# Cross-attention and RWKV layer: first piece in three transfers, new queue order, norm and bonus work moved

## The chip, the cores and the metric

The kernel runs as one program on 8 cores of one Trainium2 chip. Each core takes one of the eight batch entries and all of the weights, and the cores do not exchange data. The metric is the device time of the slowest core in microseconds (us). The span of a core runs from its first to its last instruction.

## What is computed

Two layers follow one another. Per core there are T = 100 tokens `x` and 361 context rows `ctx`, both of width C = 512. The first layer is a cross-attention block with a small MLP, the second one layer of an RWKV network (token shift, a recurrence over the tokens and a squared-ReLU channel mix). Everything is float32.

```
# layer 1 (x is the token block, ctx the 361 context rows)
h = concat([ctx, x]); q = x @ q_w + q_b                # 16 heads of 32
k, v = split(h @ kv_w + kv_b)                          # 461 keys and values
attn = softmax(where(mask, q @ k.T / 32, -inf)) @ v
y = rmsnorm(attn @ out_w + out_b + x, postnorm_w)
x1 = gelu(y @ mlp_w1 + mlp_b1) @ mlp_w2 + mlp_b2 + x
# layer 2
xa = layernorm(x1); sx = shift(xa) - xa                # shift: the token before
m = tanh((xa + sx * maa_x) @ maa_w1) @ maa_w2          # five mixes w, k, v, r, g
xf = xa + sx * (maa_f + m_f)                           # for each f of the five
w = exp(-exp(time_decay + tanh(xw @ decay_w1) @ decay_w2))
r, k, v, g = xr @ Wr.T, xk @ Wk.T, xv @ Wv.T, silu(xg @ Wg.T)
for each token: out = r . (faaaa * k v + s);  s = k v + w * s
x2 = x1 + (groupnorm(out) * g) @ Wo.T
xc = layernorm(x2); sxc = shift(xc) - xc
result = x2 + sigmoid((xc + sxc * fmaa_r) @ fWr.T) * (square(relu((xc + sxc * fmaa_k) @ fWk.T)) @ fWv.T)
```

## The kernel before

Activations lie transposed, 128 channels to a partition block and the tokens along the row, so C is four blocks (`KT` = 4, index k or m). Each engine has one program written by hand, and the engines meet through semaphores. On an engine the order of the code is the order of execution.

**Precision.** The larger products are taken from operands that are split into a rounded part (`_hi`) and the rest (`_lo`), so that one product becomes three matmuls, `hi*lo`, `lo*hi` and `hi*hi` (`split_product`, L385 to L387). The splitting is the work of the other engines. ScalarE rounds h (`h_hi`, L839), the keys (L848) and the queries (L851). VectorE rounds k_w (L1061) and v_w (L1070) and takes the rests of h (L1063), k_w (L1065), the keys (`kT_lo`, L1075) and the queries (`q_lo`, L1079). GpSimd takes the rest of v_w (`v_w_lo`, L1355).

**The front.** All loads are issued by SyncE on one queue in the order of the code (L347 to L379). First come four pieces `hk` (128x1024, 512 KB each), in which block k of h (its first 512 columns, padded) and block k of k_w (512 columns) lie side by side. Then follow a few vectors, the two halves of v_w, the two halves of q_w, the mask, v's bias and the weights of the MLP. TensorE begins with 12 matmuls on zeroed data (`keep_warm`, L392), then the key products by block k (L400): 4 with `h_hi` and `k_w_hi`, 4 with `h_lo`, 4 with `k_w_lo`. Next are the q products (L418, which wait for the q_w half), the scores of heads 0 to 3 (`scores(0)`, L445), the first value product (`values(0)`, which waits for all four `v_w_lo`), `scores(1)` and the second value product. VectorE's order is: the splitting of h and k_w, the four roundings of v_w, `kT_lo` x4, `q_lo` x4, the mask (`mask_add`, L1084), then the softmax rows (L1095). A matmul with 116 columns belongs to `values(0)`, the first with 115 to `values(1)`.

**The norms.** `layer_norm` on ScalarE (L923 to L939) computes the reciprocal deviation, loads the function table for what follows (L929) and then takes the four shares of a token's own part (L938) from the transposed activations in PSUM, which TensorE's `turn_normed` (L536) puts there. VectorE adds the part of the token before (`shifted`, L1221) and, for the first token, the part of the state (L1223). In the first norm the tiles `xe` (the normalised activations themselves) are written by ScalarE (L946, blocks 0 and 1) and VectorE (L1229, blocks 2 and 3). TensorE fills the time ahead of `turn_normed(0)` with 7 matmuls on the identity (L584). The mixes follow (`mix_first` L596, tanh L950, `mix_products` L606). In the second norm the channel mix follows (`fWk` products at L812, relu and square at L1051 and L1053, sigmoid at L1055).

**The scan.** The recurrence is done as a scan along the tokens (L1269) for each of 16 states and each half of the channels. Before a scan, VectorE forms k v (`outer`, L1260) from v spread over the partitions by TensorE (L677). After it the product with r is taken by GpSimd (`times_r`, L1391) or VectorE, and TensorE collects (L692). The bonus product r k (L1276) is VectorE's, as is the rest of v (`v_lo`, L1252, from the copy `v32` in SBUF). ScalarE keeps r, k and v out of PSUM (`value_kept` L970 and L971, `r_kept` L1004). GpSimd also forms the gate mix (L1397, L1399), which the L621 projection `project` of the gate needs.

## Time and profile before

| | us |
|---|---|
| three runs | 145.98, 148.26, 162.78 (median 148.26) |
| profiled execution | 146.89 |
| its spans, core 0 to 7 | 143.5, 143.3, 142.7, 143.7, 144.9, 142.8, 143.5, 142.7 |
| TensorE, share of the span of core 4 | 94% |
| VectorE, ScalarE, GpSimd | 68%, 53%, 28% |
| moved by DMA | 25.4 MB, mean 175 GB/s over the span |

The profile shows core 4, the slowest, unless another core is named. A timeline row gives the start, the busy time of the row's group, the engine, the line, the operation with output and inputs, the count, and in brackets the idle time of the engine ahead of it and what ended it. A row of windows gives the length of the stretch, then busy time and instructions of TensorE, its weight loads, VectorE, ScalarE and GpSimd, then the granted clock as a share of 2.4 GHz, the DMA engines' busy share and GB/s. In the waits a row names the engine, what it works on, its line, and behind the arrow what ended the wait.

### The profile page before, as it was taken

What the parts mean: (1) busy time and instruction counts of PE and PEld (TensorE: products, weight loads), DVE (VectorE), ACT (ScalarE), POOL (GpSimd) and SP (SyncE); (2) the same over time, 40 slices, a digit from 0 to 9 for tenths busy, and PEclk for the clock granted to TensorE, in tenths of its full rate; (3) what the DMA queues carried; (4) which work ended last, traced back from release to release, by engine and by line L of the source; (5) the groups of instructions that cost most, each with busy time, mean ns of one, the idle gap of its engine ahead of it and who ended that gap; (6) DMA issues with size and microseconds to landing.
All of it is one profiled execution on the core that took longest, in us unless ns stands there. A gap on an engine that the chain in (4) does not pass through costs nothing.

```text
span 144.9 us, 2946 instructions; the slowest of 8 cores (142.7 to 144.9 us)
## 1 busy us (share of the span) xinstructions
PE 135.8 (94%) x1112; PEld 116.4 (80%) x1112; DVE 98.5 (68%) x271; ACT 76.7 (53%) x198; POOL 40.5 (28%) x69
## 2 busy tenths in 40 slices
PE   7599999999999999999997988999989999999991
PEld 7488897678789899889975978999987467898890
DVE  0188768877865364779776469699999973267722
ACT  3125373768563228989873881503599703039510
POOL 2000860002100006000001000259799699920000
PEclk9959999999999999999999999999999999999998
DMA  3999999999999989999999900000000000000002
GB/s 115 192 270 318 302 304 320 308 244 318 339 326 330 349 246 258 330 314 353 330 330 351 362 9 7 0 0 0 7 2 0 0 5 0 0 0 0 5 0 57
DMA packets 6324, 25.37 MB, mean 175 GB/s; under 512 B 690, under 2 KB 1246, under 8 KB 5158
## 3 DMA queue, kind: packets, MB, share of 16 engines
q1 hardware_dynamic: 6310, 25.18, 55.0%
q8 instruction: 9, 0.15, 0.5%
q14 instruction: 5, 0.04, 0.1%
HBM read 24.97 MB, written 0.20 MB: 174 GB/s over the span
## 4 chain that ended last, share of the span: by engine, by line
PE 90%; DMA 4%; DVE 2%; issue 1%; ACT 1%; POOL 0%; DVEq 0%; ACTq 0%
PE PS L555 10%; PE PS L621 9%; PE PS L400 8%; PE PS L385 7%; PE PS L386 6%; PE PS L387 6%; PE PS L677 5%; PE PS L463 5%; PE PS L392 4%; DMA arena<-in_hk 4%; PE PS L812 3%; PE PS L700 3%; PE PS L501 3%; PE PS L418 2%; PE PS L797 2%; PE PS L692 2%
## 5 line engine op out<-in xcount | busy, mean ns | idle before, releaser
L1391 POOL TENSOR_TENSOR arena<-arena 128x200 f32<-128x200 f32 (+1 forms) x27 | 17.3, 666 | 7.0 <-ACT arena L1004 4.2
L1269 DVE TENSOR_TENSOR_SCAN arena<-PS,arena 128x200 f32<-128x200 f32 (+1 forms) x28 | 17.3, 618 | 0.0
L555 PEld LDWEIGHTS PS<-arena 128*128 128x128 f32 x128 | 16.1, 191 | 1.3
L555 PE MATMUL PS<-arena 128*128 128x100 f32 x128 | 16.3, 274 | 0.0
L621 PE MATMUL PS<-arena 128*128 128x100 f32 x112 | 14.6, 275 | 0.4 <-issue 0.4
L621 PEld LDWEIGHTS PS<-arena 128*128 128x128 f32 x112 | 13.5, 192 | 0.6 <-issue 0.6
L857 ACT ACTIVATE arena<-arena 100x461 f32<-100x461 f32 x16 | 10.7, 672 | 5.6 <-DVE arena L1095 5.6
L392 PE MATMUL PS<-arena 128*128 128x128 f32 x86 | 12.7, 303 | 1.0 <-POOL arena L1346 1.0
L392 PEld LDWEIGHTS PS<-arena 128*128 128x128 f32 x86 | 12.0, 216 | 1.3 <-POOL arena L1346 1.0
L1179 DVE TENSOR_TENSOR down_w_lo<-arena,down_w_hi 128x512 fp32r<-128x512 f32 x16 | 10.9, 689 | 1.0 <-ACT down_w_hi L909 0.5
L1260 DVE TENSOR_TENSOR arena<-PS,arena 128x198 f32<-128x198 f32 (+1 forms) x28 | 10.3, 370 | 1.1 <-PE PS L677 1.0
L1095 DVE CUSTOM_DVE_ANT_0 arena<-PS,arena 100x461 f32<-100x461 f32 x16 | 9.4, 634 | 0.4
L1355 POOL TENSOR_TENSOR v_w_lo<-arena,v_w_hi 128x512 fp32r<-128x512 f32 x4 | 5.5, 1406 | 13.7 <-DVE v_w_hi L1070 13.7
L909 ACT CAST down_w_hi<-arena 128x512 fp32r<-128x512 f32 x15 | 9.2, 617 | 0.0
L677 PE MATMUL PS<-v_values_lo,pick 128*128 128x200 f32 (+1 forms) x28 | 9.2, 344 | 0.0
L463 PEld LDWEIGHTS PS<-arena 100*115 100x115 f32 (+1 forms) x64 | 7.0, 170 | 1.1 <-issue 0.7
L463 PE MATMUL PS<-arena 100*115 100x100 f32 (+1 forms) x64 | 7.7, 263 | 0.0
L677 PE MATMUL PS<-v_values_hi,pick 128*128 128x200 f32 (+1 forms) x28 | 7.6, 284 | 0.0
L385 PE MATMUL PS<-down_w_hi,hidden_lo 128*100 128x512 f32 x16 | 7.0, 436 | 0.0
L913 ACT ACTIVATE arena<-arena 128x100 f32<-128x100 f32 x16 | 6.0, 376 | 1.5 <-DVE arena L1190 1.5
L839 ACT CAST h_hi<-arena 128x462 fp32r<-128x462 f32 x4 | 2.3, 578 | 8.4 <-DMA arena<-in_hk 8.4
L400 PE MATMUL PS<-h_hi,k_w_hi 128*128 128x462 f32 x16 | 4.8, 428 | 2.1 <-ACT h_hi L839 2.1
(192 smaller groups left out, 315.1 us busy)
## 6 DMA issues: line engine op xcount, KB each, us to landing
arena<-in_up_w SPq DMA_DIRECT2D x8, 512.0 KB, 15.2
arena<-in_down_w SPq DMA_DIRECT2D x8, 512.0 KB, 17.4
arena<-in_hk SPq DMA_DIRECT2D x4, 512.0 KB, 8.2
arena<-in_v_w SPq DMA_DIRECT2D x2, 512.0 KB, 11.6
arena<-in_q_w SPq DMA_DIRECT2D x2, 512.0 KB, 13.4
arena<-in_out_w SPq DMA_DIRECT2D x1, 1024.0 KB, 9.3
arena<-in_Wv SPq DMA_DIRECT2D x1, 1024.0 KB, 9.5
arena<-in_Wk SPq DMA_DIRECT2D x1, 1024.0 KB, 12.9
```

What stands on the lines that cost most here:

```text
L385: pe.matmul(out, left[1], right[0], start=start, stop=False)
L392: pe.matmul(PS[:, b, 0:P], w, w, start=True, stop=True)
L400: mm = pe.matmul(PS[:, K_BANKS + m, 0:KW], k_w[part_w][:, k, m * P:(m + 1) * P], h2[part_h][:, k, :], start=(k == 0 and part_w == 0 and pa ...
L463: mm = pe.transpose(PS[0:KSZ[kt], KT_BANKS[kt], j * T:(j + 1) * T], probs[g][0:T, j, KOFF[kt]:KOFF[kt] + KSZ[kt]], ident[0:T, 0:T])
L555: mm = pe.matmul(PS[:, UP_BANKS[j % len(UP_BANKS)], 0:T], up_w[:, j, k, :], normed[:, k, :], start=(k == 0), stop=(k == KT - 1))
L621: mm = pe.matmul(PS[:, PROJ_BANK[f], m * T:(m + 1) * T], l1_w[name][:, k, m * P:(m + 1) * P], xf[f][:, k, :], start=(k == 0), stop=(k == K ...
L677: mm = pe.matmul(PS[:, VB_BANKS[n % len(VB_BANKS)], ms.start * T:ms.stop * T], pick[:, t, :], flat(v2[part][:, ms, :]), start=(part == 1), ...
L857: act.activation(probs[g][0:T, j, :], S[0:T, hd % 4, :], ACT.Exp, scale=-1.0, bias=neg_max[0:T, hd:hd + 1], accum_out=row_sum[0:T, hd:hd + ...
L1179: dve.tensor_tensor(lo, down_w[:, k, :], hi.bitcast(F32), ALU.subtract).then_inc(down_lo, 1)
L1260: dve.tensor_tensor(Z[:, t, ms, 1:T], bank(VB_BANKS[n % len(VB_BANKS)])[:, ms, 0:T - 1], k32[:, ms, 0:T - 1], ALU.mult).then_inc(a_done, 1)
L1269: dve.tensor_tensor_scan(z, decay_of(half), z, 0.0, ALU.mult, ALU.add).then_inc(scan_done, 1)
L1391: pool.tensor_tensor(Z[:, t, ms, :], Z[:, t, ms, :], r32[:, ms, :], ALU.mult).then_inc(p_pool, 1)
```

## The change

1. **First piece.** `hk`'s block 0 is sent in three transfers: h's columns (`h_first`, 128x512) and k_w's columns in two halves (`k_w_first`, 128x256 each), each half of k_w with its own semaphore. TensorE waits for the half that a key matmul reads, and VectorE rounds block 0 of k_w in two operations.
2. **Queue order.** v_w, v_w, q_w, q_w, mask becomes q_w, v_w, q_w, mask, v_w.
3. **v_w's rounding** moves on VectorE: half 0 between the second and the third `kT_lo`, half 1 between the second and the third `q_lo`. `values(0)` waits for `v_w_lo` block by block.
4. **Norms.** The table loads go behind the shares (first norm) and behind the last square (second norm). All four `xe` tiles are VectorE's. TensorE's fill ahead of `turn_normed(0)` is 5 matmuls, not 7. The additions for the first token (12 in all) go from VectorE to GpSimd.
5. **Scan region.** `v_lo` reads v from PSUM, and TensorE waits for it rather than for the copy ahead of its next projections into that bank. The two bonus products go from VectorE to GpSimd, each ahead of `times_r` of its half, and read the copy of r.
6. A few semaphores are merged.

```diff
-            for k in range(KT):
-                sp.dma_start(hk[:, k, :], piece("hk", k)).then_inc(hk_in[k], 16)
+            sp.dma_start(hk[:, 0, 0:HK - C], d["h_first"]).then_inc(hk_in[0], 16)
+            for n in range(2):
+                sp.dma_start(hk[:, 0, HK - C + n * HC:HK - C + (n + 1) * HC], piece("k_w_first", n)).then_inc(kw_in[n], 16)
+            for k in range(1, KT):
+                sp.dma_start(hk[:, k, :], piece("hk", k - 1)).then_inc(hk_in[k], 16)
             sp.dma_start(consts[:, 0:EARLY], d["consts"][:, 0:EARLY]).then_inc(c_in, 16)
-            for n in range(2):
+
+            def q_piece(n):
+                sp.dma_start(q_w[:, 2 * n:2 * n + 2, :, :].rearrange("p m k c -> p (m k c)"), piece("q_w", n)).then_inc(q_in[n], 16)
+
+            def v_piece(n):
                 sp.dma_start(flat(v_w_in[:, 2 * n:2 * n + 2, :]), piece("v_w", n)).then_inc(v_in[n], 16)
-            for n in range(2):
-                sp.dma_start(q_w[:, 2 * n:2 * n + 2, :, :].rearrange("p m k c -> p (m k c)"), piece("q_w", n)).then_inc(q_in[n], 16)
+
+            q_piece(0)
+            v_piece(0)
+            q_piece(1)
             sp.dma_start(mask_in[0:T, :].bitcast(I32), d["mask"].to_broadcast([T, NCTX])).then_inc(m_in, 16)
+            v_piece(1)
             sp.dma_start(v_bias, d["v_b"].to_broadcast([P, C])).then_inc(vb_in, 16)
...
+                    if part_w == 0 and part_h == 0 and (k == 0 or m == 0):
+                        pe.wait_ge(kw_hi, m // 2 + 1 if k == 0 else k + 2)
...
             def values(kt):
                 if kt == 0:
-                    pe.wait_ge(vw_lo, KT)
 
                     pe.wait_ge(q_split, 2)
                 if kt >= 2:
                     pe.wait_ge(v_out, kt - 1)
                 for k in range(KT):
+                    if kt == 0:
+                        pe.wait_ge(vw_lo, k + 1)
                     mm = split_product(PS[0:KSZ[kt], V_BANKS[kt], :], [x[:, k, KOFF[kt]:KOFF[kt] + KSZ[kt]] for x in h2],
                                        [w[:, k, :] for w in v_w], k == 0, k == KT - 1)
                 mm.then_inc(v_full, 1)
...
-            keep_warm(7, 7, ident)
+            keep_warm(5, 7, ident)
...
-                        pe.wait_ge(xxx_done, 2 * (k + 1))
+                        pe.wait_ge(xxx_done, k + 1)
+                        pe.wait_ge(first_done, k + 1)
...
             def mix_products():
 
+                pe.wait_ge(ln_made, 2)
                 pe.wait_ge(mix_tanh, 1)
...
-            pe.wait_ge(v_kept, 1)
+            pe.wait_ge(v_lo, 1)
...
-            pe.wait_ge(rk_done, 1)
...
-            def layer_norm(n, b, following, mixes):
+            def layer_norm(n, b, mixes):
...
-                act.preload_act_table_set(following)
...
-            layer_norm(0, "ln1_b", EXPS, [("maa_x", xxx_own)])
-            for m in (0, 1):
-
-                act.wait_ge(xxx_done, 2 * (m + 1))
-                act.activation(xe[:, m, 1:T + 1], PS[:, TURN_BANKS[m], 0:T], ACT.Identity, scale=col("ln1_w", m),
-                               bias=col("ln1_b", m)).then_inc(ln_made, 1)
+            layer_norm(0, "ln1_b", [("maa_x", xxx_own)])
+            act.preload_act_table_set(EXPS)
...
-            layer_norm(1, "ln2_b", SIGMOID, [("fmaa_k", xk_own), ("fmaa_r", xr_own)])
+            layer_norm(1, "ln2_b", [("fmaa_k", xk_own), ("fmaa_r", xr_own)])
...
                 act.activation(kk[:, m, :], kk[:, m, :], ACT.Square).then_inc(kk_done, 1)
+            act.preload_act_table_set(SIGMOID)
...
             for k in range(KT):
-                dve.wait_ge(hk_in[k], 16)
-                dve.tensor_copy(k_w[0][:, k, :], k_w_raw[:, k, :]).then_inc(kw_hi, 1)
+                if k == 0:
+                    for n in range(2):
+                        cols = slice(n * HC, (n + 1) * HC)
+                        dve.wait_ge(kw_in[n], 16)
+                        dve.tensor_copy(k_w[0][:, k, cols], k_w_raw[:, k, cols]).then_inc(kw_hi, 1)
+                else:
+                    dve.wait_ge(hk_in[k], 16)
+                    dve.tensor_copy(k_w[0][:, k, :], k_w_raw[:, k, :]).then_inc(kw_hi, 1)
                 dve.wait_ge(h_hi, k + 1)
                 dve.tensor_tensor(h2[1][:, k, :], h_raw[:, k, :], h2[0][:, k, :].bitcast(F32), ALU.subtract).then_inc(h_lo, 1)
-                dve.wait_ge(kw_hi, k + 1)
+                dve.wait_ge(kw_hi, k + 2)
                 dve.tensor_tensor(k_w[1][:, k, :], k_w_raw[:, k, :], k_w[0][:, k, :].bitcast(F32),
                                   ALU.subtract).then_inc(kw_lo, 1)
-            for k in range(KT):
-                if k % 2 == 0:
-                    dve.wait_ge(v_in[k // 2], 16)
-                dve.tensor_copy(v_w[0][:, k, :], v_w_in[:, k, :]).then_inc(vw_hi, 1)
+
+            def round_v_w(n):
+                dve.wait_ge(v_in[n], 16)
+                for k in range(2 * n, 2 * n + 2):
+                    dve.tensor_copy(v_w[0][:, k, :], v_w_in[:, k, :]).then_inc(vw_hi, 1)
 
             dve.wait_ge(c_in, 16)
             for m in range(KT):
+                if m == 2:
+                    round_v_w(0)
                 dve.wait_ge(k_hi, m + 1)
                 dve.scalar_tensor_tensor(kT[1][:, m, :], PS[:, K_BANKS + m, 0:KW], col("k_b", m), kT[0][:, m, :].bitcast(F32),
                                          ALU.add, ALU.subtract).then_inc(k_out, 1)
             for m in range(KT):
+                if m == 2:
+                    round_v_w(1)
                 dve.wait_ge(q_hi, m + 1)
                 dve.scalar_tensor_tensor(q2[1][:, m, :], PS[:, Q_BANKS + m, 0:T], col("q_b", m), q2[0][:, m, :].bitcast(F32),
                                          ALU.add, ALU.subtract).then_inc(q_split, 1)
...
-                    dve.tensor_tensor(dst[:, m, 0:1], own[:, m, 0:1], first_w[name][:, m:m + 1], ALU.add).then_inc(done, 1)
...
-            for m in (2, 3):
+            for m in range(KT):
...
-                dve.tensor_tensor(v2[1][:, ms, :], v32[:, ms, :], v2[0][:, ms, :].bitcast(F32), ALU.subtract).then_inc(v_lo, 1)
+                dve.tensor_tensor(v2[1][:, ms, :], bank(PROJ_BANK[VAL])[:, ms, :], v2[0][:, ms, :].bitcast(F32), ALU.subtract).then_inc(v_lo, 1)
...
-            def bonus_product(half):
-
-                ms = HALVES[half]
-                dve.wait_ge(ku_done, 2 * half + 2)
-                dve.wait_ge(r_kept, half + 1)
-                dve.tensor_tensor(rk[:, ms, :], bank(PROJ_BANK[REC])[:, ms, :], rk[:, ms, :], ALU.mult).then_inc(rk_done, 1)
...
-                if (t, half) == (9, 0):
-                    bonus_product(0)
-                if (t, half) == (8, 1):
-                    bonus_product(1)
...
+            def first_token(n, name, own, dst):
+
+                for m in range(KT):
+                    pool.wait_ge(own_done, n * KT + m + 1)
+                    pool.tensor_tensor(dst[:, m, 0:1], own[:, m, 0:1], first_w[name][:, m:m + 1], ALU.add).then_inc(first_done, 1)
...
+            first_token(0, "maa_x", xxx_own, xxx)
...
+            def bonus_product(half):
+
+                ms = HALVES[half]
+                pool.wait_ge(ku_done, 2 * half + 2)
+                pool.wait_ge(r_kept, half + 1)
+                pool.tensor_tensor(rk[:, ms, :], r32[:, ms, :], rk[:, ms, :], ALU.mult).then_inc(rk_done, 1)
+
             mix(REC)
-            pool.wait_ge(r_kept, 1)
+            bonus_product(0)
...
-            pool.wait_ge(r_kept, 2)
+            bonus_product(1)
...
+            first_token(1, "fmaa_k", xk_own, xk2)
+            first_token(2, "fmaa_r", xr_own, xr2)
...
+                     "hk": hk[P:], "h_first": hk[0:P, 0:HK - C],
+                     "k_w_first": hk[0:P, HK - C:].reshape(P, 2, -1).transpose(1, 0, 2).reshape(2 * P, -1),
```

On the queue of SyncE the start of the program reads as follows before (`arena` is the SBUF allocation, `in_...` an input in DRAM):

```order
L348 DMA arena<-in_hk 128x1024 x4
L349 DMA arena<-in_consts 128x224
L351 DMA arena<-in_v_w 128x1024 x2
L353 DMA arena<-in_q_w 128x1024 x2
L354 DMA arena<-in_mask 100x361
L355 DMA arena<-in_v_b 128x512
L358 DMA arena<-in_up_w 128x1024 x4
```

After the change the same stretch reads:

```order
L349 DMA arena<-in_h_first 128x512
L351 DMA arena<-in_k_w_first 128x256 x2
L353 DMA arena<-in_hk 128x1024 x3
L354 DMA arena<-in_consts 128x224
L357 DMA arena<-in_q_w 128x1024
L360 DMA arena<-in_v_w 128x1024
L357 DMA arena<-in_q_w 128x1024
L365 DMA arena<-in_mask 100x361
L360 DMA arena<-in_v_w 128x1024
L367 DMA arena<-in_v_b 128x512
L370 DMA arena<-in_up_w 128x1024 x4
```

The last half of v_w now stands behind both halves of q_w and behind the mask, where it stood ahead of all three.

On VectorE, from the last rest of k_w to the first softmax row, there stood:

```order
L1065 TENSOR_TENSOR k_w_lo<-arena,k_w_hi 128x512
L1070 CAST v_w_hi<-arena 128x512 x4
L1075 SCALAR_TENSOR_TENSOR kT_lo<-PS,arena,kT_hi 128x462 x4
L1079 SCALAR_TENSOR_TENSOR q_lo<-PS,arena,q_hi 128x100 x4
L1084 TENSOR_SCALAR arena<-arena 100x361
L1095 ISA arena<-PS,arena 100x461
```

Now there stands:

```order
L1084 TENSOR_TENSOR k_w_lo<-arena,k_w_hi 128x512
L1097 SCALAR_TENSOR_TENSOR kT_lo<-PS,arena,kT_hi 128x462 x2
L1090 CAST v_w_hi<-arena 128x512 x2
L1097 SCALAR_TENSOR_TENSOR kT_lo<-PS,arena,kT_hi 128x462 x2
L1103 SCALAR_TENSOR_TENSOR q_lo<-PS,arena,q_hi 128x100 x2
L1090 CAST v_w_hi<-arena 128x512 x2
L1103 SCALAR_TENSOR_TENSOR q_lo<-PS,arena,q_hi 128x100 x2
L1108 TENSOR_SCALAR arena<-arena 100x361
L1119 ISA arena<-PS,arena 100x461
```

The roundings of v_w (CAST `v_w_hi`) have gone behind the second `kT_lo` and behind the second `q_lo`, and the mask's operation and the first row operation follow the last of them.

On ScalarE, at the first layer norm (the two operations on 100x1 are the logarithm and the exponential of the deviation, the third ACTIVATE row the shares, then `xe`, then the tanh), before:

```order
L922 ACT_TABLE_LOAD
L926 ACTIVATE arena<-arena 100x1
L928 ACTIVATE arena<-arena 100x1
L929 ACT_TABLE_LOAD
L938 ACTIVATE arena<-PS,arena 128x100 x4
L946 ACTIVATE arena<-PS,arena 128x100 x2
L950 ACTIVATE arena<-PS 128x100
```

and now:

```order
L938 ACT_TABLE_LOAD
L942 ACTIVATE arena<-arena 100x1
L944 ACTIVATE arena<-arena 100x1
L953 ACTIVATE arena<-PS,arena 128x100 x4
L958 ACT_TABLE_LOAD
L962 ACTIVATE arena<-PS 128x100
```

The second table load has gone behind the four shares, and the two `xe` tiles are no longer there.

## Rows read from the trace of the kernel before

**Rows 1.** Cores: span from first to last instruction, mean granted clock.
```profile
core 3: 143.7 us, clock 1.000
...
core 4: 144.9 us, clock 0.986
```

**Rows 2.** Page, part 1: busy us (share of the span) and instructions.
```profile
PE 135.8 (94%) x1112; PEld 116.4 (80%) x1112; DVE 98.5 (68%) x271; ACT 76.7 (53%) x198; POOL 40.5 (28%) x69
```

**Rows 3.** Waits of TensorE, core 4: us in total, times, longest.
```profile
PE PS L621 <- issue: 0.4, 1, 0.4
...
PE PS L812 <- DVE arena L1223: 0.3, 1, 0.3
```

**Rows 4.** Timeline, core 3: start, us, engine, line, operation, [idle before].
```profile
6.40 1.09 PE L400 MATMUL PS<-h_hi,k_w_hi 128*128 128x462 f32 x4 [0.97 <-ACT h_hi L839]
```

**Rows 5.** Timeline, core 4: keys, v_w, end of first value product, milestone.
```profile
7.52 1.76 PE L400 MATMUL PS<-h_hi,k_w_hi 128*128 128x462 f32 x4 [2.05 <-ACT h_hi L839]
...
14.52 0.77 DVE L1070 CAST v_w_hi<-arena 128x512 fp32r<-128x512 f32 x2 [0.52 <-DMA arena<-in_v_w]
...
15.03 5.50 POOL L1355 TENSOR_TENSOR v_w_lo<-arena,v_w_hi 128x512 fp32r<-128x512 f32 x4 [13.72 <-DVE v_w_hi L1070]
...
25.86 0.39 PE L385 MATMUL PS<-v_w_hi,h_lo 128*116 128x512 f32 x1
...
27.46 0.49 PE L385 MATMUL PS<-v_w_hi,h_lo 128*115 128x512 f32 x1
```

**Rows 6.** Windows, core 4: length; busy us (instructions); PEclk, DMA share, GB/s.
```profile
7.50:11.00 3.50, 3.48 (x9) 3.03 (x10) 3.15 (x6) 0.91 (x2) 0.00 (x0) 0.52 0.96 275
```

**Rows 7.** Windows, core 3, same stretch.
```profile
7.50:11.00 3.50, 3.50 (x18) 3.03 (x18) 2.60 (x7) 1.16 (x2) 0.00 (x0) 1.00 0.96 275
```

**Rows 8.** Timeline, core 3: mask, first row operation, milestone.
```profile
22.50 0.35 DVE L1084 TENSOR_SCALAR arena<-arena 100x361 f32<-100x361 int32 x1 [0.85 <-DMA arena<-in_mask]
...
22.89 0.64 DVE L1095 CUSTOM_DVE_ANT_0 arena<-PS,arena 100x461 f32<-100x461 f32 x1
...
26.06 0.49 PE L385 MATMUL PS<-v_w_hi,h_lo 128*115 128x512 f32 x1
```

**Rows 9.** Timeline, core 0: q products, milestone.
```profile
17.67 3.81 PE L418 MATMUL PS<-arena 128*128 128x100 f32 x32 [1.05 <-DMA arena<-in_q_w]
...
26.02 0.49 PE L385 MATMUL PS<-v_w_hi,h_lo 128*115 128x512 f32 x1
```

**Rows 10.** Tile in_q_w, core 3 (transfers issued at 4.8 and 5.5 us).
```profile
L353 SPq DMA_DIRECT2D arena<-in_q_w x2: 669/725/781, 4.8 to 5.5; - x2
...
DMA to landing us min/median/max: 12.3/12.8/13.3
```

**Rows 11.** Timeline, core 4: first layer norm.
```profile
80.68 1.28 ACT L929 ACT_TABLE_LOAD   x1
...
81.82 0.51 PE L536 MATMUL PS<-arena 100*128 100x100 f32 x4
...
82.11 1.41 ACT L938 ACTIVATE arena<-PS,arena 128x100 f32<-128x100 f32 x4
...
84.56 0.25 ACT L950 ACTIVATE arena<-PS 128x100 f32<-128x100 f32 x1 [0.38 <-PE PS L596]
```

**Rows 12.** Lines by form, core 4: count, busy us, mean ns, idle.
```profile
L1252 DVE TENSOR_TENSOR v_values_lo<-arena,v_values_hi 128x200 fp32r<-128x200 f32 x2 | 1.7, 848 | 0.2 <-ACT arena L971 0.2
...
L1276 DVE TENSOR_TENSOR arena<-PS,arena 128x200 f32<-128x200 f32 x2 | 0.7, 338 | 0.0
```

**Rows 13.** Timeline, core 4: products by r on GpSimd.
```profile
95.91 5.31 POOL L1391 TENSOR_TENSOR arena<-arena 128x200 f32<-128x200 f32 x9 [4.15 <-ACT arena L1004]
```

**Rows 14.** Timeline, core 4: second layer norm.
```profile
129.77 1.28 ACT L929 ACT_TABLE_LOAD   x1
...
130.33 0.71 PE L536 MATMUL PS<-arena 100*128 100x100 f32 x4
...
131.07 2.71 ACT L938 ACTIVATE arena<-PS,arena 128x100 f32<-128x100 f32 x8
```

26 lines of the change are left out of this document (15 added, 11 removed).

## The prediction

> **What bounds the kernel now.** I first read the spans of the cores, since the time is that of the slowest. Core 4 ends at 144.9 us, core 3 at 143.7 [rows 1], so what makes one core late comes first. Its mean granted clock is 0.986 there and 1.000 on core 3. Then the page's busy line [rows 2]: TensorE is busy 94% of the span. The waits of TensorE give short stalls late in the kernel, of 0.4 and 0.3 us [rows 3]. For nearly all of the span the time is TensorE's queue, and a microsecond won at the front is kept.
>
> The front differs by core. On core 4 the first key matmul starts at 7.52, after 2.05 us idle behind the rounding of h, and on core 3 at 6.40, after 0.97 us [rows 4, 5]. Between 7.5 and 11.0 core 4 has a mean granted clock of 0.52 (mostly the 1.2 GHz level) and starts 9 matmuls. Core 3 stays at 1.00 (2.4 GHz) and starts 18 [rows 6, 7]. So core 4 lost 1.1 us by the late start and about 3.5/2 = 1.7 us by the clock. The other cores wait elsewhere: core 0 has 1.05 us idle before the q products, waiting for q_w, and core 3's VectorE waits 0.85 us for the mask, until 22.50 [rows 8, 9].
>
> I use one milestone, the start of the second value product (the L385 matmul with 115 columns): 27.46 on core 4, 26.06 on core 3, 26.02 on core 0 [rows 5, 8, 9]. Span less milestone is 117.4 on core 4 and 117.6 on core 3. Behind it the cores run alike, so the forecast is milestone + 117.5, less what the later edits save. The profiled execution took 146.89 with a span of 144.9, so 2.0 us lie around the span. The three runs of before are 145.98, 148.26 and 162.78; I forecast against the profiled 146.89, 1.4 under their median.
>
> **First piece in three transfers.** h's half of the 512 KB piece goes first, then k_w's two halves. The whole piece landed on core 4 in time for a matmul at 7.52. If transfer time goes by bytes, three quarters (h and the first half of k_w) save up to a quarter of the 6 us from issue, 1.5 us. If the receipt dominates, they save nothing. I take 1.3 us: core 4 starts near 6.2, idle for under 1 us. Core 3 kept its clock after 0.97 us [rows 4, 7], so I take core 4's 1.7 as saved too. On core 4 alone this is worth 3.0 us of TensorE time. Cores that received the piece early have the 12 warm-up matmuls in front and gain nothing. The two extra issues on SP (0.5 us each, like the others) are hidden: the q_w halves already land 12.3 us and more after their issue [rows 10].
>
> **q_w ahead of v_w.** q_w's first half takes the place of v_w's first, some 3 us earlier, so core 0's 1.05 us and core 3's 0.34 us (the like wait) go. Without its wait core 0 would have the milestone at 26.02 - 1.05 = 25.0. That is my floor for every core.
>
> **What becomes late next: v_w's last half.** It is now behind three halves and the mask, and its rounding stands in VectorE's order between the second and third q_lo. Behind that wait are two q_lo, the mask's tensor_scalar and the whole softmax row work, and on GpSimd the last two subtractions for v_w_lo. Call the landing L. GpSimd's route: one cast (0.77/2 = 0.39), two subtractions (5.50/4 = 1.37 each), then the last quarter of the first value product and a scores round, 27.46 - 25.86 = 1.60 [rows 5]. That puts the milestone at L + 4.7. VectorE's route: two casts 0.77, two q_lo of at most 0.35 (no row here is for them; the mask's larger operation takes 0.35), the mask 0.35, then what core 3 shows from its first row operation to the milestone, 26.06 - 22.89 = 3.17 [rows 8]. Together this is L + 4.9, and the later route counts.
>
> L from both sides: the bytes ahead of the last of {two q_w halves, two v_w halves, mask} are the same set as before, only in another order. So L is not before the last half of q_w landed, 5.5 + 13.3 = 18.8 on core 3 [rows 10], and about when the mask landed, which core 3 shows as 22.50. I take 22.2 for the slowest core, near the mask's row, as the mask is now ahead. Milestone 22.2 + 4.9 = 27.1: on the slowest core the front gains only 27.46 - 27.1 = 0.4 us, and a core like 3 loses 1.0. At L = 18.8 the floor of 25.0 rules.
>
> **First layer norm.** TensorE runs two warm matmuls fewer (0.3 us, as two of the four transposes take 0.26), so the ScalarE shares start at about 81.8, not 82.11. The table load, which lay beside VectorE's scaling at 80.68, now follows the four shares: 81.8 + 1.41 + 1.28 = 84.5 in place of the tanh at 84.56 [rows 11]. I take 0.1 us. Without the two dropped matmuls the load would cost 0.2. The two xe tiles moved to VectorE are of the shares' size (1.41/4 = 0.35 each) and lie beside TensorE's first mix products and the tanh.
>
> **Scan region.** VectorE loses two products of 0.338. The two v_lo read SBUF alone at 0.848 on average [rows 12] and now read PSUM, as the 0.338 product of the same shape does. The first lies beside TensorE's products, so 0.7 + 0.5 = 1.2 us is what VectorE's chain loses. TensorE has hardly any slack against it, so most is not realised. GpSimd takes a product of 0.59 (5.31/9) before its nine back-to-back ones [rows 13], and it is GpSimd's gate mix that TensorE's 0.4 us L621 wait ends on. Gain 0.3, between -0.6 (GpSimd passes on its product) and 1.2. First-token additions move to GpSimd, where nothing is queued then.
>
> **Second layer norm.** The table load ends at 129.77 + 1.28 = 131.05 and the shares start at 131.07, though the transposes started at 130.33. In the first norm shares started beside a load that had ended earlier. There the first share came 82.11 - 81.82 = 0.3 after the first transpose, so here shares start at about 130.65: 0.4 us [rows 11, 14]. L812 waited 0.3 us for a first-token addition [rows 3], which is in line with that. The new load, behind the squares, lies beside the fr and fv products.
>
> **Sum.** 0.4 + 0.1 + 0.3 + 0.4 = 1.2 us: span 143.7, time **145.7 us**.
>
> **Rivals.**
> A, v_w in time. The mask costs little and L stays near 20, so the floor of 25.0 rules. For it: it is 141 KB beside halves of 512 KB. Against it: core 3's wait. 25.0 + 117.5 - 0.8 + 2.0 = 143.7, 2.2% faster.
> B, slower. Place: VectorE's wait at the second rounding of v_w. Price: each us of L past 22.6 is a us of milestone. Before is matched when the milestone is 27.46 + 0.8 = 28.3, L = 23.4. For it: core 3 got the mask only at 22.50, and its last half of q_w at 18.8, so the small transfer took up to 3.7 us. At L = 24.5 the time is 24.5 + 4.9 + 117.5 - 0.8 + 2.0 = 148.1, 0.8% slower; slower by over 2% needs L of 26.3.
> C, the split does not bring h earlier, and a core with a late first piece still runs at the low clock. Its milestone stays 27.46, and only 0.8 of late gains remain: 146.1.
> D, small transfers cost more. Two more transfers and shorter packets hold up all that is queued behind them. At 1 us for the front, L is 23.2 and the time 146.7. The Trainium skill (DMA: Bandwidth & Descriptors, Rules for kernel authors) asks for large transfers and calls those under 64 KB mostly overhead. The new ones have 128 and 256 KB, above that figure but far under its 1 MiB for bandwidth. No trace here has such a piece at the front.
>
> **How the numbers follow.** Forecast 0.42, A 0.17, B 0.12 (0.04 of it over 2%), C 0.14, D 0.15. The likeliest gives 145.7. The range starts at A's 143.7 and reaches to B's 148.1, which leaves less than 0.2 outside. Over 2% is about what a measurement of this kernel can tell from no change. Faster by that needs under 144.0: most of A and a little of the forecast, 0.17. Slower 0.04, within 0.79.
>
> **What would show it.** Right: on every core the first L400 starts by 6.4 at granted clock 1.00; L418 has no wait; VectorE waits for in_v_w at 20 to 22.5 before its third v_w rounding; the milestone is 4.5 to 5 us after; the L621 and L812 stalls shrink. Wrong: no such wait on VectorE (A), an L400 group near 0.44 us a matmul (C), or a v_w wait that ends past 23 us on most cores (D). The sum fails most easily in L.

## The result, and the profile after

The changed kernel is a little slower: the ratio of its time to that of before is 1.008, with a 95% interval of 1.004 to 1.012. Its profiled execution took 146.58 us, with a span of 144.7 us on the slowest core (before: 146.89 and 144.9). In part of the executions the cores of one or both dies run at a granted clock of about 0.82 for most of the kernel, of most kernels here and not equally often; the ratio leaves these out, the plain medians (147.94 after, 156.38 before) don't, and spans below are those of cores with a mean clock of 0.995 or more, where nothing else is said. By that measure the median core took 143.9 us after (153 cores of 22 executions) and 143.4 to 143.6 before (15 to 38 cores in three sets of executions). So the median core lost 0.3 to 0.5 us, and the slowest core by the ratio 1.2 us. In 15 of the 22 executions of the changed kernel at least one core has a mean clock of 0.990 or less; the seven without took 146.58 to 147.19 us.

The forecast was 145.7 us, 0.8% faster than the profiled execution of before. By the ratio the time went the other way. In the profiled executions all that was lost was lost in the first 28 us.

The spans of cores 0 to 7 in the profiled execution of the changed kernel are 144.7, 144.1, 144.7, 144.0, 144.2, 144.2, 143.8 and 143.8 us, with mean clocks of 0.996 to 1.000.

Core 4, the slow one of [rows 1], gained 0.7. Core 3 lost 0.3. Cores 2 and 7, the fastest of before (142.7 both), are now at 144.7 and 143.8. The cores have come together, on the slow side. Part 1 of the page says little, since the shares are nearly as in [rows 2] (TensorE 94%, VectorE 67%, GpSimd 30%). The waits of TensorE on core 2 (us in total, times, longest) say more:

```profile
PE PS L397 <- POOL v_w_lo L1368: 1.5, 2, 1.2
...
PE PS L622 <- ACT arena L962: 0.8, 1, 0.8
...
PE PS L414 <- ACT h_hi L855: 0.3, 1, 0.3
```

The late stalls of [rows 3] (L621 and L812) are gone. New is the first row: TensorE stands 1.5 us inside the first value product, for the rest of v_w. (Line numbers are those of each kernel: the scores are L445 before and L459 here, the first line of a value product is L385, L393 or L397, a row operation of the softmax is the CUSTOM_DVE of L1095 or L1119.)

The timeline of core 0 shows the first 28 us. On this core the q products have no wait (1.05 us in [rows 9]):

```profile
2.13 1.38 SPq L353 DMA_DIRECT2D arena<-in_hk  x3
3.54 0.58 ACT L855 CAST h_hi<-arena 128x462 fp32r<-128x462 f32 x1 [1.52 <-DMA arena<-in_h_first]
...
9.23 0.58 ACT L855 CAST h_hi<-arena 128x462 fp32r<-128x462 f32 x1 [5.12 <-DMA arena<-in_hk]
...
9.86 1.11 PE L414 MATMUL PS<-h_hi,k_w_hi 128*128 128x462 f32 x4 [0.42 <-ACT h_hi L855]
...
17.54 3.71 PE L431 MATMUL PS<-arena 128*128 128x100 f32 x32
...
23.03 0.76 DVE L1090 CAST v_w_hi<-arena 128x512 fp32r<-128x512 f32 x2 [1.51 <-DMA arena<-in_v_w]
...
24.16 0.95 DVE L1108 TENSOR_SCALAR arena<-arena 100x361 f32<-100x361 int32 x1
...
28.32 0.49 PE L397 MATMUL PS<-v_w_hi,h_lo 128*115 128x512 f32 x1
```

h is indeed there at 3.5 us. But the second block of h comes at 9.23, TensorE waits 0.42 us for it at 9.86, and the keys end at 17.54. Before they ended on this core at 17.67 - 1.05 = 16.62. VectorE then waits 1.51 us for v_w's last half, as foreseen, and the second value product (the milestone) starts at 28.32, against 26.02 before.

Only three of the eight cores (0, 2 and 6) have that wait. Core 7 has none, and is late all the same. First its rows of before, then those of after:

```profile
16.85 3.82 PE L418 MATMUL PS<-arena 128*128 128x100 f32 x32 [0.77 <-DMA arena<-in_q_w]
...
21.32 0.34 DVE L1084 TENSOR_SCALAR arena<-arena 100x361 f32<-100x361 int32 x1
...
21.69 0.64 DVE L1095 CUSTOM_DVE_ANT_0 arena<-PS,arena 100x461 f32<-100x461 f32 x1
...
25.20 0.49 PE L385 MATMUL PS<-v_w_hi,h_lo 128*115 128x512 f32 x1
```

```profile
17.38 3.71 PE L431 MATMUL PS<-arena 128*128 128x100 f32 x32
17.71 1.30 DVE L1097 SCALAR_TENSOR_TENSOR kT_lo<-PS,arena,kT_hi 128x462 fp32r<-128x462 f32 x2 [3.42 <-ACT kT_hi L864]
18.94 0.75 DVE L1090 CAST v_w_hi<-arena 128x512 fp32r<-128x512 f32 x2
...
21.28 1.41 DVE L1090 CAST v_w_hi<-arena 128x512 fp32r<-128x512 f32 x2
...
22.43 2.75 POOL L1368 TENSOR_TENSOR v_w_lo<-arena,v_w_hi 128x512 fp32r<-128x512 f32 x2 [0.36 <-DVE v_w_hi L1090]
...
23.07 0.97 DVE L1108 TENSOR_SCALAR arena<-arena 100x361 f32<-100x361 int32 x1
...
23.89 0.49 PE L397 MATMUL PS<-v_w_hi,h_lo 128*116 128x512 f32 x1 [0.25 <-POOL v_w_lo L1368]
...
24.07 0.64 DVE L1119 CUSTOM_DVE_ANT_0 arena<-PS,arena 100x461 f32<-100x461 f32 x1
...
25.23 0.49 PE L397 MATMUL PS<-v_w_hi,h_lo 128*116 128x512 f32 x1 [0.39 <-POOL v_w_lo L1368]
...
26.11 0.78 PE L459 MATMUL PS<-kT_hi,q_lo 32*100 32x462 f32 x4
...
27.24 0.49 PE L397 MATMUL PS<-v_w_hi,h_lo 128*115 128x512 f32 x1
```

The 1.41 us are two casts of unequal length. The line's instructions on this core (shortest, median and longest in ns):

```profile
L1090 DVE CAST v_w_hi<-arena x4: 415/418/1071, 18.9 to 22.3; 128x512 fp32r<-128x512 f32 x4
```

The one of 1.07 us started at 21.28, beside GpSimd's second subtraction (19.43 to 22.06). The milestone of core 7 was at 25.20 and is at 27.24. In between: the keys end 1.30 later (17.38 against 16.85 - 0.77 = 16.08), the wait of 0.77 for q_w is gone, and from the start of the q products to the milestone it takes 9.86 and not 8.35 us, 1.51 more. 1.30 - 0.77 + 1.51 = 2.04. Behind the milestone the core takes 0.9 us less than before (143.8 - 27.24 = 116.6, before 142.7 - 25.20 = 117.5). That leaves the core 1.1 us slower.

VectorE has no gap in this stretch. The casts of v_w stood in idle time ahead of the keys' rests and now stand behind the first of them, with 0.75 and 1.41 us. The mask's operation takes 0.97 us where it took 0.34. So the first row operation starts 6.69 us behind the q products' start, 1.85 more than before (21.69 - 16.85 = 4.84).

Two routes lead from the late casts to the milestone. By GpSimd, whose subtractions wait for the casts, TensorE waits twice inside the first value product (0.25 and 0.39 us), and the second scores round starts at 26.11. By VectorE, the row operations must have read the first scores before TensorE overwrites them: the round's first four matmuls take 0.78 us and not 0.46. In mask_op_early below, where that group takes 0.46, the round's start is 0.82 us ahead of the milestone. Here it is 1.13, so GpSimd's route alone would have led to about 26.9. VectorE's ends last on this core, by 0.3 us only.

### The profile page after: what moved, and what is told of

It is laid out like the page before. It is cut to its first block, busy times and chain, and to the rows that moved or that the text cites. A ratio compares the mean times of both kernels' runs of the same rounds, so it can differ in the third digit from the quotient of the medians.

```text
span 144.7 us, 2948 instructions; the slowest of 8 cores (143.8 to 144.7 us)
## 1 busy us (share of the span) xinstructions
PE 136.1 (94%) x1108; PEld 115.4 (80%) x1108; DVE 96.4 (67%) x260; ACT 76.0 (53%) x196; POOL 42.9 (30%) x83
## 4 chain that ended last, share of the span: by engine, by line
PE 76%; DMA 10%; SPq 5%; POOL 2%; ACT 2%; DVE 2%; issue 1%; DVEq 0%
DMA arena<-in_v_w 10%; PE PS L569 10%; PE PS L637 9%; PE PS L397 6%; PE PS L399 6%; PE PS L398 6%; PE PS L693 5%; PE PS L477 5%; PE PS L404 4%; PE PS L716 3%; PE PS L828 3%; PE PS L515 3%; PE PS L812 2%; PE PS L708 2%; PE PS L499 2%; PE PS L459 2%
## 5 line engine op out<-in xcount | busy, mean ns | idle before, releaser
L1413 POOL TENSOR_TENSOR arena<-arena 128x200 f32<-128x200 f32 (+1 forms) x27 | 16.9, 662 | 1.5 <-DVE arena L1292 1.5
L569 PEld LDWEIGHTS PS<-arena 128*128 128x128 f32 x128 | 16.1, 191 | 1.3
L569 PE MATMUL PS<-arena 128*128 128x100 f32 x128 | 16.3, 274 | 0.0
L404 PE MATMUL PS<-arena 128*128 128x128 f32 x82 | 13.3, 322 | 1.0 <-POOL arena L1359 1.0
L637 PEld LDWEIGHTS PS<-arena 128*128 128x128 f32 x112 | 13.5, 192 | 0.3 <-issue 0.3
L404 PEld LDWEIGHTS PS<-arena 128*128 128x128 f32 x82 | 12.5, 232 | 1.3 <-POOL arena L1359 1.0
L1203 DVE TENSOR_TENSOR down_w_lo<-arena,down_w_hi 128x512 fp32r<-128x512 f32 x16 | 10.9, 689 | 1.0 <-ACT down_w_hi L925 0.5
L1119 DVE CUSTOM_DVE_ANT_0 arena<-PS,arena 100x461 f32<-100x461 f32 x16 | 9.4, 634 | 0.6 <-PE PS L459 0.3
L397 PE MATMUL PS<-v_w_hi,h_lo 128*115 128x512 f32 (+1 forms) x16 | 6.9, 429 | 1.5 <-POOL v_w_lo L1368 1.5
L397 PE MATMUL PS<-down_w_hi,hidden_lo 128*100 128x512 f32 x16 | 7.0, 436 | 0.0
## 6 DMA issues: line engine op xcount, KB each, us to landing
arena<-in_up_w SPq DMA_DIRECT2D x8, 512.0 KB, 17.5
arena<-in_q_w SPq DMA_DIRECT2D x2, 512.0 KB, 10.9
```

Source lines behind the costliest of these rows:

```text
L397: pe.matmul(out, left[1], right[0], start=start, stop=False)
L404: pe.matmul(PS[:, b, 0:P], w, w, start=True, stop=True)
L569: mm = pe.matmul(PS[:, UP_BANKS[j % len(UP_BANKS)], 0:T], up_w[:, j, k, :], normed[:, k, :], start=(k == 0), stop=(k == KT - 1))
L637: mm = pe.matmul(PS[:, PROJ_BANK[f], m * T:(m + 1) * T], l1_w[name][:, k, m * P:(m + 1) * P], xf[f][:, k, :], start=(k == 0), stop=(k == K ...
L1119: dve.tensor_tensor_reduce(S[0:T, hd % 4, :], PS[0:T, SCORE_BANKS + hd % GH, 0:NKEY], mask_add[0:T, :], -1.0 / DH, 3.0e38, ALU.add, ALU.mi ...
L1203: dve.tensor_tensor(lo, down_w[:, k, :], hi.bitcast(F32), ALU.subtract).then_inc(down_lo, 1)
```

## Experiments

Two measures carry the verdicts: m, the time from the start of the q products to the milestone on the cores of the profiled execution, and the median span. Theory 1 was at first that of the prediction, the landing of v_w's last half. After the first four kernels theory O (VectorE's order) took its place. Theory 2, Q, I and J are stated with the experiments that test them. The diffs are cut: `...` or `<mask>` (the mask's transfer) stands for code left out, and several statements may share a line.

| kernel | h block 2 rounded | q products | m | mask op | milestone | median span (cores) |
|---|---|---|---|---|---|---|
| before | 7.8 | 17.1 | 8.36 | 0.34 | 25.7 | 143.4 to 143.6 |
| changed | 9.25 | 17.56 | 9.87 | 0.97 | 27.6 | 143.9 (153) |
| mask_last | 9.1 | 17.4 | 9.86 | 0.97 | 27.3 | 143.8 (31) |
| whole_first | 7.9 | 16.5 | 9.87 | 0.97 | 26.6 | 142.9 (7) |
| late_only | 7.7 | 17.3 | 8.34 | 0.34 | 26.1 | 142.2 (22) |
| old_queue | 9.4 | 18.0 | 9.44 | 0.97 | 27.6 | 143.9 (25) |
| split_v_first | 9.1 | 18.0 | 8.35 | 0.34 | 26.4 | 143.2 (40) |
| mask_op_early | 9.05 | 17.4 | 9.71 | 0.99 | 27.1 | 144.0 (34) |
| vqvq_split | 9.6 | 17.9 | 8.79 | 0.34 | 26.6 | 143.4 (27) |
| vqvq_whole | 7.6 | 16.5 | 9.49 | 0.34 | 25.7 | 142.3 (28) |
| two_parts | 8.4 | 16.8 | 10.06 | 0.97 | 26.9 | 143.5 (15) |
| mid_split | 8.6 | 16.9 | 8.76 | 0.34 | 26.1 | 142.7 (45) |

(Columns 2 to 6 are medians over the cores of one profiled execution at clock 0.995 or more, 4 to 8 of them. pool_late and mid_whole had no such core in the profiled execution.)

Read by pairs that differ in one edit, the table gives the split three times: changed against whole_first 1.0 us, split_v_first against late_only 1.0, vqvq_split against vqvq_whole 1.1. VectorE's order is worth 0.7 (old_queue against split_v_first). The queue order by itself is worth nothing with VectorE's new order (changed and old_queue, 143.9 both). The late edits give back 1.0 to 1.4 (late_only against before). 1.0 + 0.7 less these is 0.3 to 0.7, and the median core lost 0.3 to 0.5.

**mask_last: the mask's transfer behind v_w.**

```
             q_piece(0); v_piece(0); q_piece(1)
-            <mask>
             v_piece(1)
+            <mask>
```

> The changed kernel with the mask's transfer behind v_w's last half (q_w, v_w, q_w, v_w, mask). Theory 1 (the front ends with the landing of v_w's last half, which the mask ahead of it makes late): the second rounding of v_w starts near 21.0 us on the slowest core and not near 23.0, VectorE waits for the mask at its own operation instead, the second value product starts near 26.5, and the median span of the cores falls by 1.0 us or more, to 143.0 or less. Theory 2 (the three-part first piece makes h and k_w of the later blocks late, and the order of q_w, v_w and mask hardly matters): the span stays at 144.1 within 0.3.

The wait for v_w is gone on all eight cores, and the milestone is at 26.8 to 27.9 all the same, with m at 9.86. Core 3:

```profile
17.44 3.71 PE L431 MATMUL PS<-arena 128*128 128x100 f32 x32
...
21.33 1.40 DVE L1090 CAST v_w_hi<-arena 128x512 fp32r<-128x512 f32 x2
...
23.12 0.97 DVE L1108 TENSOR_SCALAR arena<-arena 100x361 f32<-100x361 int32 x1
...
27.30 0.49 PE L397 MATMUL PS<-v_w_hi,h_lo 128*115 128x512 f32 x1
```

VectorE does not wait for the mask either. So the landing that I had made the heart of the forecast costs something on a few cores only: the median span moves by 0.1. Theory 1 falls as the main cause.

**whole_first: the first piece in one transfer.**

```
-            sp.dma_start(hk[:, 0, 0:HK - C], d["h_first"]).then_inc(hk_in[0], 16)
-            for n in range(2):
-                sp.dma_start(hk[:, 0, HK - C + n * HC:HK - C + (n + 1) * HC], piece("k_w_first", n)).then_inc(kw_in[n], 16)
-            for k in range(1, KT):
-                sp.dma_start(hk[:, k, :], piece("hk", k - 1)).then_inc(hk_in[k], 16)
+            for k in range(KT):
+                sp.dma_start(hk[:, k, :], piece("hk", k)).then_inc(hk_in[k], 16)
...
```

The wait of TensorE for each half of k_w and the rounding of block 0 in two operations go with it.

> The changed kernel with the first piece of h and k_w whole again, as one transfer of 512 KB; nothing else is undone. Theory 1: the second block of h is rounded near 7.8 us and not near 9.3, the q products start near 16.7 and not near 17.5, but VectorE's second rounding of v_w still begins at 21.3 to 23.0, so the start of the second value product (27.2 to 28.3) and the median span (144.1) do not move by more than 0.4. Theory 2: they fall by the 0.8 us that the q products gain, to 143.3. In both, a core whose first piece lands after 6.5 us shows a low granted clock again.

Core 2 of it:

```profile
5.44 0.58 ACT L850 CAST h_hi<-arena 128x462 fp32r<-128x462 f32 x1 [3.42 <-DMA arena<-in_hk]
...
8.21 0.58 ACT L850 CAST h_hi<-arena 128x462 fp32r<-128x462 f32 x1 [2.20 <-DMA arena<-in_hk]
...
16.58 3.71 PE L426 MATMUL PS<-arena 128*128 128x100 f32 x32
...
26.45 0.49 PE L393 MATMUL PS<-v_w_hi,h_lo 128*115 128x512 f32 x1
```

The first block of h comes 1.9 us later than on core 0 of the changed kernel, and the second 1.0 us earlier. The q products start 1.0 us earlier (16.58 against 17.54), m stays 9.87, and the milestone falls with them. My expectation for the milestone (0.4 at most) was a miss, and that of theory 2 came out: the split costs 1 us of TensorE's time. The low clock behind a late first piece did not show: on core 4 of this run h was rounded at 6.95 and the keys started at 7.67, with a mean clock of 1.000. Core 3 of late_only, at 7.50, was likewise at 1.000. But TensorE had been idle ahead of them for 1.28 and 1.02 us, and on core 4 of before for 2.05.

**late_only: the front of before, with the norms' and the scan's edits.** The first piece, the queue order and VectorE's order are undone.

```
+            round_v_w(0)
+            round_v_w(1)
             dve.wait_ge(c_in, 16)
             for m in range(KT):
-                if m == 2:
-                    round_v_w(0)
...
```

> The changed kernel with the front of before: first piece whole, queue v_w, v_w, q_w, q_w, mask, and v_w rounded ahead of the keys' rests. Kept are the norms' and the scan's edits. Span less the start of the second value product was 117.5 before and 116.4 on the slowest core of the changed kernel. If that difference is the late edits' own, this kernel gives 116.4 with the start of the second value product where it was before (25.2 to 26.1), so a median span of 142.2, 1.2 under before. If the late part was shorter only because the front was late (it absorbed waits), the median span is that of before, 143.4.

Span less milestone is 116.4 to 116.6 on the cores at full clock, the same as in the changed kernel, with the milestone where it was before. The median span is 142.2, as expected. By the distance from the milestone the late edits save 1.0 us by themselves; by the medians late_only is 1.2 to 1.4 under before.

**old_queue and split_v_first: the queue of before, without and with VectorE's order of before.** The two differ in the second edit below alone, which only split_v_first has.

```
-            q_piece(0); v_piece(0); q_piece(1); <mask>; v_piece(1)
+            v_piece(0); v_piece(1); q_piece(0); q_piece(1); <mask>
```

```
+            round_v_w(0)
+            round_v_w(1)
             dve.wait_ge(c_in, 16)
...
-                if m == 2:
-                    round_v_w(0)
...
-                if m == 2:
-                    round_v_w(1)
```

> The changed kernel with the queue order of before alone (v_w, v_w, q_w, q_w, mask); the three-part first piece and VectorE's new order stay. Theory 1: no wait for v_w on VectorE, a wait of TensorE for q_w of about 0.7 us comes back ahead of the q products, and the mask's landing (21 to 22.5) is waited for; the second value product starts near 26.3 and the median span is near 142.8. Theory 2: the late blocks of h and k_w stay, so the span is 144.1 or, with the wait for q_w on top, 144.8.

> The changed kernel with the queue order of before and with VectorE rounding all of v_w ahead of the keys' rests, as before; the three-part first piece and the late edits stay. It differs from the kernel old_queue in VectorE's order alone. There the second value product started 9.68 us after the last key matmul on every core, whether q_w was waited for (up to 0.67 us) or not, and VectorE's mask operation took 0.97 us. Theory O (VectorE's new order is what made the front late: four roundings of 0.38 us moved out of idle time into the stretch behind the keys, and the mask's operation beside GpSimd's subtractions takes 0.97 and not 0.34 us): the second value product starts 8.3 us after the start of the q products, so at 26.2 to 26.9 in place of 27.1 to 27.7, the mask's operation takes 0.34, and undisturbed cores have a median span of 143.1, 0.8 under old_queue. Theory Q (the q products and the landings set the front, VectorE's order is hidden): 143.9 as in old_queue.

In old_queue the wait for q_w came back (up to 1.3 us), and yet the milestone is where the changed kernel has it: 9.7 us behind the last key matmul, whether q_w was waited for by 1.3 us or not at all. The late casts on VectorE hide that wait. Theory 1 had put the milestone at 26.3. In split_v_first, core 0:

```profile
14.59 0.76 DVE L1090 CAST v_w_hi<-arena 128x512 fp32r<-128x512 f32 x2 [0.43 <-DMA arena<-in_v_w]
...
17.70 3.82 PE L431 MATMUL PS<-arena 128*128 128x100 f32 x32 [0.19 <-DMA arena<-in_q_w]
...
22.21 0.35 DVE L1107 TENSOR_SCALAR arena<-arena 100x361 f32<-100x361 int32 x1
...
26.05 0.49 PE L397 MATMUL PS<-v_w_hi,h_lo 128*115 128x512 f32 x1
```

m is 8.35 again and the mask's operation 0.35. The median span is 0.7 lower than with the new order. This pair shows the core of theory O: with the new order the front hangs on VectorE's late casts, with the old one on TensorE's q products. It does not tell whether the casts act through VectorE's own row operations or through GpSimd.

**mask_op_early: the mask's operation ahead of the second rounding.**

```
                 if m == 2:
+                    dve.wait_ge(m_in, 16)
+                    dve.tensor_scalar(mask_add[0:T, 0:NCTX], ...)
                     round_v_w(1)
...
-            dve.wait_ge(m_in, 16)
...
```

> The changed kernel with VectorE's mask operation ahead of the second rounding of v_w and not behind the last rest of the queries. Theory O: on cores that wait for v_w's last half (second rounding at 23.0) the operation falls into that wait and the second value product starts about 0.3 to 0.6 us earlier; on the others the same operations stand in the same stretch, so that only what GpSimd's overlap added can go: 0 to 0.6 us, if the operation is then 0.34. If it is near 0.97 again with GpSimd at its first two subtractions, nothing is gained on those cores. Theory Q: no change anywhere.

On seven of the eight cores the operation took 0.98 or 0.99 us, with GpSimd at its first two subtractions, and the span did not move (144.0). On core 4 GpSimd ended 0.24 us after the operation began (at 21.71), and it took 0.45. Core 0:

```profile
19.20 2.62 POOL L1368 TENSOR_TENSOR v_w_lo<-arena,v_w_hi 128x512 fp32r<-128x512 f32 x2 [17.89 <-DVE v_w_hi L1090]
...
21.05 0.99 DVE L1103 TENSOR_SCALAR arena<-arena 100x361 f32<-100x361 int32 x1
...
21.96 0.75 DVE L1090 CAST v_w_hi<-arena 128x512 fp32r<-128x512 f32 x2
...
23.09 0.62 DVE L1119 CUSTOM_DVE_ANT_0 arena<-PS,arena 100x461 f32<-100x461 f32 x1
...
23.91 0.49 PE L397 MATMUL PS<-v_w_hi,h_lo 128*116 128x512 f32 x1 [0.50 <-POOL v_w_lo L1368]
...
25.16 0.49 PE L397 MATMUL PS<-v_w_hi,h_lo 128*116 128x512 f32 x1 [0.30 <-POOL v_w_lo L1368]
...
26.04 0.46 PE L459 MATMUL PS<-kT_hi,q_lo 32*100 32x462 f32 x4
...
26.86 0.49 PE L397 MATMUL PS<-v_w_hi,h_lo 128*115 128x512 f32 x1
```

This kernel tells the two routes apart. The mask's operation now takes the overlap with GpSimd, and the two casts behind it take 0.75 us, not 1.41. On core 0 the first row operation starts 5.93 us behind the q products' start (17.16), where core 7 of the changed kernel had 6.69. VectorE's route is 0.76 us shorter, and m fell only from 9.86 to 9.70. TensorE waits 0.50 and 0.30 us for `v_w_lo`, and the scores round behind it has no wait: GpSimd's route sets the time here. On the two cores that waited over 0.3 us for v_w's last half (3 and 4) the milestone came 4.88 and 4.89 us behind its landing, against 5.29 in the changed kernel. That is the gain of 0.3 to 0.6 that was expected for such cores.

**pool_late: late_only, with GpSimd's last two subtractions put off until the mask's operation.**

```
             for k in range(KT):
+                if k == 2:
+                    pool.wait_ge(q_split, 2)
                 pool.wait_ge(vw_hi, k + 1)
```

> The kernel late_only (front of before, late edits kept) with one wait more: GpSimd begins its third v_w subtraction only when the second rest of the queries is done. VectorE's own order and inputs are those of late_only, where its mask operation took 0.34 us with GpSimd idle. Theory O: beside GpSimd's subtraction the same operation takes 0.97 us. If the long operation came from its place in VectorE's order (a wait counted in it, or what stands ahead), it stays at 0.34. In both the second value product comes later than in late_only, as GpSimd's last two subtractions end near 24.5.

VectorE's order is that of before, and its mask operation takes 0.60 to 1.02 us on the eight cores, where late_only had 0.34 or 0.35 on all eight. Core 0:

```profile
19.87 2.50 POOL L1358 TENSOR_TENSOR v_w_lo<-arena,v_w_hi 128x512 fp32r<-128x512 f32 x2 [4.38 <-DVE q_lo L1091]
...
21.62 0.96 DVE L1096 TENSOR_SCALAR arena<-arena 100x361 f32<-100x361 int32 x1
```

So it is GpSimd at work that stretches it, not its place. The milestone came at 26.1 to 27.1; with mean clocks of 0.825 to 0.828 on these cores it is not compared with the table.

**vqvq_split and vqvq_whole: VectorE's order of before, v_w and q_w in turn.**

```
-            q_piece(0); v_piece(0); q_piece(1); <mask>; v_piece(1)
+            v_piece(0); q_piece(0); v_piece(1); q_piece(1); <mask>
```

> The changed kernel with VectorE's order of before (all of v_w rounded ahead of the keys' rests) and the queue v_w, q_w, v_w, q_w, mask. Theory O with the split's cost of 1 us on the later blocks of h: no wait for q_w, the last key matmul ends near 17.4, the second value product starts 8.3 to 8.6 us later, near 25.9, and undisturbed cores have a median span of 142.4, against 144.0 for the changed kernel. If v_w's last half lands after 17.5 us, the keys' rests wait for it and the gain is under 1 us. Theory Q: 143.9.

> As vqvq_split, but with the first piece of h and k_w whole: the front of before with v_w, q_w, v_w, q_w in turn, and the late edits. Theory O: the keys end near 16.5, q_w's first half has landed, the second value product starts 8.3 to 8.6 us later, at 25.0, and the median span of undisturbed cores is 141.4 to 141.6, 0.7 under late_only (142.2) and 1 us under vqvq_split. Where the first piece lands after 6.5 us a core is later by as much and may show a low granted clock.

Both missed the expected gain: 143.4 where 142.4 was expected, and 142.3 where 141.4 to 141.6 was. The wait ahead of the q products is gone, but q_w's second half is the last of the four halves in this queue. TensorE waits for it in the middle of the q products, on seven of eight cores of vqvq_whole (0.70 to 1.43 us) and on four of vqvq_split (0.23 to 1.24). On core 2 of vqvq_whole:

```profile
15.76 1.92 PE L426 MATMUL PS<-arena 128*128 128x100 f32 x16
...
16.34 0.97 DVE L1079 CAST v_w_hi<-arena 128x512 fp32r<-128x512 f32 x2 [2.04 <-DMA arena<-in_v_w]
...
18.39 2.03 PE L426 MATMUL PS<-arena 128*128 128x100 f32 x16 [0.70 <-DMA arena<-in_q_w]
...
24.95 0.49 PE L393 MATMUL PS<-v_w_hi,h_lo 128*115 128x512 f32 x1
```

m is 9.19 there (9.49 in the median), 0.84 over the 8.35 of before, and 0.70 of that is the wait. v_w's last half landed at 16.3 to 18.8 us, and all four rests of the keys stand behind its rounding. That costs little: on cores 0, 5 and 6 of vqvq_split, where it was rounded at 18.0 to 18.4 and q_w was not waited for in this way, m is 8.42 to 8.59. vqvq_whole is no better than late_only's 142.2, and vqvq_split no better than split_v_first's 143.2.

**two_parts: h and k_w of the first piece in one transfer each.**

```
-            for n in range(2):
-                sp.dma_start(hk[:, 0, HK - C + n * HC:HK - C + (n + 1) * HC], piece("k_w_first", n)).then_inc(kw_in[n], 16)
+            sp.dma_start(hk[:, 0, HK - C:HK], d["k_w_first"]).then_inc(kw_in[0], 16)
...
```

> The changed kernel with k_w's part of the first piece in one transfer of 256 KB, so the first piece is two transfers, not three. SyncE issued the second block of h and k_w at 2.13 us in the changed kernel and at 1.2 us before; here it is issued at 1.7. Theory I (each further transfer in front holds back the later blocks by its issue and by what it costs the queue): the second block of h is rounded near 8.7 us (9.3 with three transfers, 8.0 with one), the q products start near 17.0 to 17.2 (17.55 and 16.5), the second value product 9.9 us later and the median span of undisturbed cores falls by 0.3 to 0.5 to 143.5. Theory J (the small packets of 1 KB of k_w's halves are the cost, not the number of transfers): all of the 1 us comes back, and the median is that of whole_first, 143.0.

The second block of h was rounded at 7.7 to 8.8 us (median 8.4), the q products started at 16.0 to 17.1 and the median span is 143.5: between one transfer and three, which is theory I by the median. Only four cores of the profiled execution could be used, and they spread over more than the difference, so a part for the packet size is not excluded.

**mid_whole and mid_split: v_w's first half rounded ahead of the keys' rests, the second half between the second and the third.** The queue is that of vqvq.

```
+            round_v_w(0)
             dve.wait_ge(c_in, 16)
             for m in range(KT):
                 if m == 2:
-                    round_v_w(0)
+                    round_v_w(1)
...
-                if m == 2:
-                    round_v_w(1)
                 dve.wait_ge(q_hi, m + 1)
```

> First piece whole, late edits kept, queue v_w, q_w, v_w, q_w, mask, and VectorE rounds v_w's first half ahead of the keys' rests and the second half between the second and the third of them. Theory O: no wait for q_w and none for v_w; of the two roundings (0.76 us) about 0.4 lies in VectorE's slack beside the q products, so the second value product starts 8.7 us after the q products' start, at 24.9 to 25.5, and the median span of undisturbed cores is 141.8, under late_only's 142.2. Where the mask lands past 22 us it sets the time and nothing is gained over late_only.

> As mid_whole, but with the first piece in three transfers as in the changed kernel. The q products start near 17.5 and the second value product 8.7 us later, at 26.2; the median span of undisturbed cores is 142.7, 0.9 above mid_whole and 1.2 under the changed kernel.

mid_split's median span is the 142.7 that was expected: 1.2 us under the changed kernel and 0.7 to 0.9 under before, so by the median core it beats both. Its fastest execution took 144.70 us, against 145.91 for before and 146.58 for the changed kernel, but that is one execution. On core 2:

```profile
16.86 3.71 PE L431 MATMUL PS<-arena 128*128 128x100 f32 x32
...
18.41 0.75 DVE L1090 CAST v_w_hi<-arena 128x512 fp32r<-128x512 f32 x2
...
25.27 0.49 PE L397 MATMUL PS<-v_w_hi,h_lo 128*115 128x512 f32 x1
```

There is no wait for q_w or v_w on this core and m is 8.41, so one rounding of a half, 0.75 us, fits almost wholly into VectorE's slack beside the q products. Cores 6 and 7 say the same (8.41 and 8.52). The parts of the expectation did not all hold, though: the q products start at 16.9 and not 17.5, and on cores 0, 1 and 3 TensorE waits 0.53 to 1.35 us for q_w's second half, as in the vqvq kernels, with m at 9.00, 9.37 and 9.84. The median m is 8.76, so the two misses make up for each other in part. Of mid_whole only 2 cores in 7 executions had a mean clock of 0.995 or more (141.1 and 142.2); whether it beats late_only stays open. The ratio of its time to that of before, nearly all of it from cores at a clock of about 0.82 in both, is 0.993 (0.991 to 0.996).

## Why the prediction was wrong, step by step

**First piece in three transfers: wrong, and the step that failed is "the two extra issues on SP are hidden".** I had looked at what that does to q_w, and not at the transfers right behind, the other three blocks of h and k_w. SyncE issued the second block at 2.13 us, which is 0.9 us later than before, and ScalarE rounded it 1.4 us later (median 9.25 against 7.8). TensorE began no later than before, but then waited for k_w's second half inside the first block (0.4 to 1.5 us on five cores), and on six of eight cores 0.2 to 0.5 us for the second block, whose key matmuls start at 9.2 to 10.2 us; before, all cores but core 4 had them at 7.7 to 9.0. Undoing the split (whole_first) gave 1.0 us back, and the two other pairs with and without it say 1.0 and 1.1. The price is that of rival D, which I had put at 1 us for the front and given 0.15, but D counted it through the landing of v_w's last half, and its sign, a wait that ends past 23 us on most cores, showed on two cores only. The second half of the step held on core 4 of the profiled execution (first key matmul at 6.13, where I had 6.2; mean clock 0.998), and not as a gain for the slowest core. In the changed kernel 15 of 22 executions have at least one core with a mean clock of 0.990 or less (23 of 176 cores, spans of 145.4 to 147.7 us), and of before 6 of the 80 cores that ran above 0.9 in the three sets. No trace shows those cores of the changed kernel, so where they lost the clock stays open, and with it the part of the 1.2 us that the median core does not show. In mask_op_early, which has the same first piece, core 1 lost 2.42 us behind the first block, and the clock with it. Its timeline, then the windows of [rows 6]'s form:

```profile
7.10 1.00 PE L414 MATMUL PS<-h_hi,k_w_lo 128*128 128x462 f32 x4
...
10.52 1.69 PE L414 MATMUL PS<-h_hi,k_w_hi 128*128 128x462 f32 x4 [2.42 <-ACT h_hi L855]
```

```profile
7.50:10.50 3.00, 0.60 (x3) 0.19 (x1) 0.43 (x2) 0.58 (x1) 0.00 (x0) 1.00 0.94 328
10.50:14.50 4.00, 3.98 (x12) 3.47 (x13) 3.55 (x7) 1.59 (x4) 0.00 (x0) 0.57 1.01 321
```

It is the pattern of [rows 5, 6], one block later. On this core the gap had moved, not gone.

**q_w ahead of v_w: the wait went, the gain did not come.** No core waits for q_w, which had been 0.77 us on core 7. But old_queue, with the wait back, has the same median span (143.9) and milestone (27.6): with VectorE's new order the q products were no longer what the milestone waited for.

**What becomes late next: the landing was right in kind, and the floor was wrong.** I put L at 22.2 and the slowest cores had 23.0. From there to the milestone I had 4.9 us and it was 5.3 (28.32 - 23.03), since I took the mask's operation at 0.35 and it took 0.95 beside GpSimd's subtractions. (My terms add up to 5.0 with each `q_lo` at 0.35; the two took 0.55.) But this route binds on three cores of eight. On the others my floor of 25.0 should have held, and 27.2 to 27.7 was measured. The floor was wrong because it took the time from the q products to the milestone from the kernel of before (8.35 us). In it VectorE had rounded v_w in time in which it was idle (the cast at 14.52 in [rows 5]). I had counted the two casts behind the landing, and not that all four now stand in the stretch ahead of the row operations and of GpSimd's subtractions, both of which the milestone waits for, nor that GpSimd at work stretches a cast (1.07 us, not 0.42) and the mask's operation. I took these at nothing on every core that does not wait for the landing. m went to 9.87. split_v_first against old_queue shows it, and mask_op_early shows that GpSimd's route, which I had at 0.2 us under VectorE's, is indeed close behind.

**Late edits: right, a little better than forecast.** I had 0.8 us and it was 1.0 to 1.1. By the distance from the milestone, core 0 before and core 2 after: the first norm up to the first mix product 57.43 and 57.31 (0.1, as forecast: the two dropped matmuls came back as a longer wait for the tanh, 0.8 us and not 0.4), from there to the end of the scans 33.3 and 32.8 (0.5, forecast 0.3), from the second norm's first transpose to the last matmul 11.4 and 10.9 (0.5, forecast 0.4). The shares of the second norm now start with no load in front, 0.34 us behind the transposes (130.93 and 130.59 on core 2; 0.74 in [rows 14]).

`v_lo` from PSUM takes 354 ns on average, where it took 848 in [rows 12]. No run takes the late edits apart, so how much each of them gave is not shown beyond these distances.

**The sum.** For the slowest core I had -0.4 for the front and -0.8 behind it. On core 4, from which I counted, the front came to +0.3 (27.46 to 27.74). On the slowest cores of after it is +0.9 (28.32), with -1.1 behind. So the profiled span fell by only 0.2. The median core, which was not slow before, got 1.9 us later in front (25.7 to 27.6). The forecast leaned on one core that had been unlucky in the profiled execution, so the 1.7 us at the low clock stood in the sum as something the change would win each time. The profiled time lies within the range that was given; that is luck, since the terms that carry the front were wrong.

## What to carry to other kernels

A transfer that is split to let the first engine start sooner delays the blocks behind it, here by 1.4 us, of which the later issue is 0.9; look at the second block before counting the first. When an instruction moves on an engine, ask whether it leaves idle time and enters a stretch that a later engine waits for: what exceeds the slack there goes on the path, even if all it waits for is there. Here 1.85 us more on VectorE became 1.51 us of m. And when a semaphore is satisfied in halves, look for the wait for the second half: in the vqvq kernels it was where the gain went. Take the gain from the median core, not from the slowest one of a single execution, whose lateness may have been chance.

## What the runs showed of the hardware that was not expected

- VectorE's int32-to-float32 operation on 100x361 elements in SBUF takes 0.34 us with GpSimd idle and 0.94 to 1.02 us beside GpSimd's 128x512 subtractions, with values between where they overlap in part. A 128x512 cast of v_w takes 0.42 us, and on core 7 of the changed kernel 1.07 beside such a subtraction. VectorE's `kT_lo`, which reads PSUM and SBUF, shows no such stretch: on the same core two take 1.30 us at 17.71, with GpSimd idle until 19.43, and two take 1.30 at 19.60, beside it.
- Two halves of a transfer that are issued 0.47 us apart were not ready 0.47 us apart. On core 0 of the changed kernel they landed 3.2 and 4.9 us after their issue: k_w's halves were rounded at 4.38 and 6.58 us, the second after a wait of 1.91 us. The large transfers had been issued behind them by then; whether these held it up is not shown.
- A first key matmul as late as on core 4 of before is not always followed by the low clock: three cores with it at 7.5 to 7.7 us have mean clocks of 0.986, 1.000 and 1.000. What differs is the idle time of TensorE ahead of it: 2.05, 1.02 and 1.28 us. Three more traced cores had a gap of over 2 us at the front, and each then ran below full clock: 2.42 us on core 1 of mask_op_early (0.57 in the 4 us behind it), 2.44 on core 6 of old_queue (0.50 in 3.5 us), 2.07 on core 6 of split_v_first (0.65 in 3.8 us). The two in the queues of before were waits for q_w.
